# Grouped attention's queries: VectorE sums the next unit ahead of scaling this one, with two buffers of squares

### What does this kernel compute?

```python
# x: (16, 56, 256); Wq: (256, 16 heads * 128)
q = (hidden_states @ Wq).reshape(B, S, N_HEADS, HEAD_DIM)
q = rms_norm(q, q_norm_w)      # w * (q * rsqrt(mean(q*q) + 1e-6))
...
scores = einsum('bqhd,bkhd->bhqk', q, k) * HEAD_DIM ** -0.5
```

### Which lines change?

VectorE's loop is cut into two helpers. It now takes the sum and the mean of unit u, then the scaling of unit u-1. The squares get a second buffer, and ScalarE's wait for the sum goes back by one unit. The products, the power, the turns, the copies and all shapes stay.

```diff
-        sq = sb(nc, ctx, "gq_sq", [PT, 512])
+        sq = sb(nc, ctx, "gq_sq", [PT, 2, 512])
...
                 if u < QUADS:
                     act.wait_ge(s.product, u + 1)
-                    if u >= 1:
-                        act.wait_ge(s.ssq, u)
-                    nc.scalar.square(sq[:], ps[0:PT, u % 4, :]).then_inc(s.squared, 1)
+                    if u >= 2:
+                        act.wait_ge(s.ssq, u - 1)
+                    nc.scalar.square(sq[:, u % 2], ps[0:PT, u % 4, :]).then_inc(s.squared, 1)
...
-            for u in range(QUADS):
+            def sums(u):
                 if u == QUADS // 2:
                     dve.wait_ge(pre.w_high, 1)
                     nc.vector.tensor_tensor(k.wk_split[:, 1], wraw[:], k.wk_split[:, 0], ALU.subtract).then_inc(pre.w_split, 1)
                 dve.wait_ge(s.squared, u + 1)
                 if u >= 2:
                     dve.wait_ge(s.mean, u - 1)
-                nc.vector.tensor_reduce(ssq[:, u % 2, :], quad(sq[:]), AX.X, ALU.add).then_inc(s.ssq, 1)
+                nc.vector.tensor_reduce(ssq[:, u % 2, :], quad(sq[:, u % 2]), AX.X, ALU.add).then_inc(s.ssq, 1)
                 dve.wait_ge(s.ssq, u + 1)
                 if u >= 2:
                     dve.wait_ge(s.rms, u - 1)
                 nc.vector.tensor_scalar(mean[:, u % 2, :], ssq[:, u % 2, :], 1.0 / XD, 1e-6, ALU.mult, ALU.add)\
                     .then_inc(s.mean, 1)
+
+            def scale(u):
                 dve.wait_ge(s.rms, u + 1)
                 if u >= 2:
                     dve.wait_ge(s.turned, u - 1)
                 nc.vector.tensor_tensor(quad(qn[:, u % 2, :]), quad(ps[0:PT, u % 4, :]),
                                         rms[:, u % 2, :].unsqueeze(2).broadcast_to([PT, 4, 128]), ALU.mult)\
                     .then_inc(s.normed, 1)
+
+            for u in range(QUADS + 1):
+                if u < QUADS:
+                    sums(u)
+                if u:
+                    scale(u - 1)
```

### What does the profiler show before the change?

The page is one execution under the profiler, slowest core; times in us unless marked ns, Lnnn a source line. Parts: engine busy times, 40 slices in busy tenths (PEclk is TensorE's granted clock), DMA queues, the critical chain, the costliest instruction groups (busy, mean ns, idle before and its releaser), DMA issues. The chain is left out here.

```text
span 3374.9 us, 44903 instructions
## 1 busy us (share of the span) xinstructions
PE 2965.1 (88%) x14908; PEld 2203.2 (65%) x14908; DVE 1893.8 (56%) x2952; ACT 1160.8 (34%) x1900; POOL 1207.5 (36%) x962
## 2 busy tenths in 40 slices
PE   6989998998989878859767859999999999999768
PEld 4548646653954564439433338888888888888665
DVE  5755865575666542222465537665656666666451
ACT  2232232223323221111122325555555545555330
POOL 1304232331423130023032446565655555554110
PEclk9899999999999989969878979999999999999979
DMA  1250043015003316668335221122212222221100
GB/s 41 69 147 8 13 122 95 14 55 149 20 21 111 106 57 279 269 226 302 135 112 177 84 101 62 62 83 62 77 63 71 74 65 72 72 77 44 38 39 11
DMA packets 256698, 311.13 MB, mean 92 GB/s; under 512 B 84560, under 2 KB 191008, under 8 KB 250672
## 3 DMA queue, kind: packets, MB, share of 16 engines
q1 hardware_dynamic: 195760, 193.44, 17.8%
q10 hardware_dynamic: 55920, 77.12, 7.1%
q0 software_dynamic: 4800, 37.63, 3.1%
HBM read 237.62 MB, written 73.29 MB: 92 GB/s over the span
## 5 line engine op out<-in xcount | busy, mean ns | idle before, releaser
L2248 POOL TENSOR_TENSOR gx_krms_sb<-gx_kmean_sb,minus_half_sb 125x4 f32<-125x4 f32 x192 | 193.8, 1009 | 439.8 <-DVE gx_kmean_sb L2295 439.8
L2116 PE MATMUL gx_ps_k<-ga_wk_sb,ga_piece_sb 128*125 128x512 f32 x1152 | 319.6, 416 | 7.6 <-PEq L1802 6.6
L2139 PE MATMUL gx_ps_s<-gx_khalf_sb,gx_qhalf_sb 128*112 128x500 f32 x1152 | 297.8, 404 | 28.5 <-issue 17.3
L2169 PE MATMUL gx_ps_o<-gx_pT_sb,gx_val_sb 125*128 125x224 f32 x1536 | 314.6, 355 | 0.1
L2309 DVE TENSOR_REDUCE gx_negmax_sb<-gx_ps_s 112x1 f32<-112x1500 f32 x128 | 220.2, 1720 | 155.2 <-PE gx_ps_s L2139 155.1
L2169 PEld LDWEIGHTS gx_ps_o<-gx_pT_sb,gx_val_sb 125*128 125x128 f32 x1536 | 280.7, 190 | 0.4 <-ACT gx_pT_sb L2195 0.3
L2139 PEld LDWEIGHTS gx_ps_s<-gx_khalf_sb,gx_qhalf_sb 128*112 128x112 f32 x1152 | 197.7, 178 | 82.4 <-issue 24.1
L2268 POOL TENSOR_TENSOR gx_khalf_sb<-gx_kT_sb,gx_khalf_sb 128x1500 fp32r<-128x1500 f32 x64 | 217.0, 3391 | 81.4 <-ACT gx_khalf_sb L2235 81.4
L2116 PEld LDWEIGHTS gx_ps_k<-ga_wk_sb,ga_piece_sb 128*125 128x125 f32 x1152 | 207.8, 190 | 46.8 <-issue 6.9
L473 PE MATMUL gv_psv<-gv_wv_sb,gv_vraw_sb 128*128 128x512 f32 x480 | 225.7, 618 | 14.2 <-ACT gv_vstage_sb L481 12.1
L2293 DVE TENSOR_REDUCE gx_kssq_sb<-gx_ksq_sb 125x4 f32<-125x512 f32 x192 | 131.6, 685 | 186.5 <-ACT gx_ksq_sb L2204 185.0
(11 more groups left out here) (324 smaller groups left out, 5778.7 us busy)
## 6 DMA issues: line engine op xcount, KB each, us to landing
gx_val_sb<-values_hbm SPq DMA_DIRECT2D x64, 768.0 KB, 4.7
values_hbm<-gv_vstage_sb ACTq DMA_DIRECT2D x120, 256.0 KB, 2.1
ca_kv_sb<-c_ctx SPq DMA_DIRECT2D x16, 1536.0 KB, 10.7
ca_kvT_sb<-c_ctxT SPq DMA_DIRECT2D x16, 1500.0 KB, 15.2
ga_raw_sb<-x_ctxT SPq DMA_DIRECT2D x48, 500.0 KB, 5.4
gv_vraw_sb<-c_pieces ACTq DMA_DIRECT2D x60, 256.0 KB, 2.7
values_hbm<-fm_vstage_sb ACTq DMA_DIRECT2D x44, 256.0 KB, 2.4
scratch_q<-gq_qT_sb SPq DMA_DIRECT2D x8, 896.0 KB, 3.6
```

The costliest lines, as they stand in the source:

```text
L2116: last = nc.tensor.matmul(ps_k[0:KT, tile % 2, :], piece[:, slot, a, c, lo:lo + KT], wk[:, b, c, :], start=((c, a, b) == terms[0]), stop=( ...
L2139: last = nc.tensor.matmul(ps_s[0:PT, b, 0:KS], qhalf[:, j, of_q, 2 * h:2 * h + 2, :], khalf[:, h // 2 % 2, of_k, b * KS:(b + 1) * KS], sta ...
L2169: last = nc.tensor.matmul(ps_o[:, 0, 0:2 * PT], val[0:KT, h // 2 % 2, x, :], pT[:, x], start=(x == 0), stop=(x == NKT - 1))
L2248: nc.gpsimd.tensor_tensor(krms[:, tile % 2], kmean[:, tile % 2], k.minus_half[0:KT, 0:4], ALU.pow)\
```

### How long did it take before?

| What | Value |
|---|---|
| Median of 3 runs | 3387.16 us (3377.94 to 3389.99) |
| Profiled execution, its own time | 3377.04 us |
| Span of its trace | 3374.9 us |
| Mean granted TensorE clock | 0.938 |
| Busy over the span: TensorE | 2965.1 us (88%) |
| VectorE | 1893.8 us (56%) |
| ScalarE | 1160.8 us (34%) |
| GpSimd | 1207.5 us (36%) |
| First and last start of the scaling (L1907) | 1867.1 and 1951.5 us |

### What did the forecast say?

The prediction took the bound to pass from the VectorE and GpSimd loop to TensorE: 0.29 to 0.4 us gained over 30 steady units, 8 to 12 us, giving 3377 us, range 3364 to 3390.

### Faster or slower?

New time over old: 0.9966, so close to no change.

The changed kernel took 3376.19 us (median of 20 runs, 3367.24 to 3386.43) beside 3388.60 us for the kernel before (median of 20 runs). The ratio is 0.9966, with a 95% interval of 0.9957 to 0.9975, so the gain lies between 8.5 and 14.6 us.

A forecast was written before the change was run, and what follows sets the result against it.

The forecast's parts named there:

- The loop that was broken: Stage's 32 units: sum 0.675, mean about 0.2, power 1.007, scaling 0.69 us on VectorE and GpSimd set the 2.60 us period.
- The new bound: In the stage's steady units TensorE sets the pace, a turn every 2.2 us; a unit gains 0.29 to 0.4 us.
- The second buffer: In the stage's loop, a second buffer of squares lets ScalarE square ahead of the sum; no separate size given.
- The hole in the middle: At the middle unit, GpSimd's split ahead of a power leaves TensorE idle 3.84 us; running ahead hides at most 1 us.
- The way to slower: Mean beside GpSimd held up, 0.5 us more a unit less 0.3 gained: about 3393 us; chance of over 0.5% slower 0.05.

### Why the time was near the forecast, and which step behind it failed

**The main cause.** The gain comes from the new order of VectorE's work. In the kernel before, VectorE took sum and mean, waited for GpSimd's power, and scaled, in one loop of 2.606 us a unit; it sat idle 35.8 us in the stage for the power. Taking the next unit's sum and mean ahead of the scaling puts VectorE's work into that wait, which falls to 2.5 us, and the unit to 2.267 us. The 22 steady units give 7.5 us, the stage as a whole 9.7 us (84.36 to 74.63 us from the first scaling to the last). The measured ratio of 0.9966 (0.9957 to 0.9975) means 8.5 to 14.6 us, and the stage's 9.7 lie within it; the medians lie 12.4 us apart, and the 2.7 us beyond the stage aren't resolved from the scatter of single executions. With the new order alone and one buffer of squares the kernel took 3375.23 us beside 3387.52 us, and the stage 74.46 us: the order is the whole cause.

**The loop that was broken: right.** The prediction named sum, mean, power and scaling as the loop. With the power computed twice per unit in the changed kernel, the steady unit stayed at 2.268 us: the power no longer counts in it.

**The new bound: this step failed.** The prediction said that what sets the pace passes from VectorE and GpSimd to TensorE, whose own work it put at 2.2 to 2.32 us a unit, for a gain of 0.29 to 0.4 us. The gain was 0.339 us, but TensorE's work is 2.105 us: with the turns put one unit later and a fifth bank, and no work taken away, every steady unit took 2.105 us, with TensorE busy 25.00 of 25.00 us, and the whole kernel 3365.98 us beside 3387.52 before. What holds the changed kernel at 2.267 us is a new wait. VectorE takes its work in order, and the sum of the next unit now stands ahead of this unit's scaling. So a turn waits for its scaling, that for the next unit's sum, that for its square, and that for the next unit's product; the product after it stands behind the turn in TensorE's queue. From a square's start to the turn that it holds up are 2.17 us (1886.25 to 1888.42), from there over the product to the next square of this loop 2.36 (to 1890.78); the 4.53 us for two units are twice 2.267, seen as starts 2.1 and 2.4 us apart in turn. That the size came out was luck: this loop happens to lie inside the bounds that were taken for TensorE.

**The second buffer: given a part that it doesn't have.** The prediction had it let ScalarE square ahead of the sum, as a part of the mechanism. With two buffers of squares and VectorE's old order the time was the same: 3388.71 us, ratio 1.0007 (0.9992 to 1.0022), unit 2.607 us, idle time for the power 37.9 us. In the new order the sum has read the one buffer (1885.14) well before the next product lets ScalarE square (1886.25), so a second is not needed.

**The hole in the middle: right in that it stays.** At the middle unit, where VectorE and GpSimd also split data for the next stage, the prediction kept the delay and let running ahead hide at most 1 us of it. The five differences between scalings around it, less five steady units, were 16.59 - 5 x 2.606 = 3.6 us before and 15.20 - 5 x 2.267 = 3.9 us after, so running ahead hid nothing of it. The scaling that could have gone ahead now stands behind a mean that took 2.08 us and not 0.17 beside GpSimd's split, and TensorE's four products after the hole took 3.28 us and not 1.88. In the kernel before they took 3.22 us as well, but the units right behind the hole were back at 2.61 and 2.62 us, as its loop did not run over TensorE.

**The two ends: left out of the sum.** At the start the changed kernel lost 0.5 us: TensorE idled 2.69 us before its first turn, and the next four products took 3.58 us. In the kernel before TensorE idled 1.85 us there, and the products took 1.88 us. Slow products cost the old order nothing: with the second buffer alone TensorE idled 2.18 us there and the four products took 3.11 us, and the first three differences between scalings were 7.83 us together, beside 7.82 before. At the end 1.4 us came free, as the last unit's sum and mean are done before the scaling ahead of it.

**The way to slower: didn't come about.** The prediction feared that the mean, once it runs beside GpSimd's power, is held up in each unit. In steady state the power that starts at 1885.41 ends 1.0 us later, and the next mean comes at 1887.60 and takes 0.17 us as before. Only beside the splits is it stretched.

### What carries over to other kernels?

Putting the next unit's first half ahead of this unit's second half fills a wait, but in an engine's queue it also ties this unit to the next one's inputs. Ask which engine must now run one unit further ahead for that, and let it: here a turn one unit later, made with one bank more, brought the stage from 74.6 to 64.5 us, a little more than the reordering itself had brought (84.4 to 74.6). A buffer helps only where its wait ended last: two buffers of squares in the old order left the time at 3388.71 us. A busy engine need not be the bound: TensorE was busy 28.33 of 29.00 us in the changed kernel's steady state, and with the same work on it a unit still went from 2.267 to 2.105 us.

### What did the runs show of the hardware?

VectorE's mean over 112 x 4 numbers takes 0.17 us, and took 2.08 us at the middle unit, from 1912.80 to 1914.88, where GpSimd's power ended at 1913.03 and its split ran from 1913.00 to 1914.85. Just before, that power took 2.52 us and not 1.01, while VectorE subtracted two tiles (1910.95 to 1912.17). The Trainium skill, page "SBUF — State Buffer", section "Who interferes with whom", says that VectorE and GpSimd share a pair of ports as an exclusive lock, which a one-input operation such as this mean can take in a two-port mode and an operation with two SBUF inputs takes against GpSimd's reads. By that rule whoever issues first gets the pair, and the other waits for the whole of its operation. The trace agrees that each engine held the other up, but not with who went first: the power began 0.44 us ahead of the subtraction and ended 0.86 us behind it, and the mean, begun 0.20 us ahead of the split, ended only with it. Which mode the mean was in, no run shows.

TensorE's granted clock fell in this stage next to its idle times. The kernel before, at the start of its stage and behind its middle unit:

```profile
1867.86 0.61 PE L1850 MATMUL gq_pt<-ident_sb,gq_qn_sb 112*128 112x112 f32 x4 [1.85 <-DVE gq_qn_sb L1907]
1868.31 1.88 PE L1841 MATMUL gq_ps<-gq_w_sb,xnT_sb 128*112 128x512 f32 x4
...
1913.56 3.22 PE L1841 MATMUL gq_ps<-gq_w_sb,xnT_sb 128*112 128x512 f32 x4
```

Ahead of four products that took 3.2 to 3.6 us, partly at the lower level of 1.2 GHz, it had been idle 3.84 us (kernel before, middle; granted clock 0.86 from 1906 to 1917 us), 2.69 and 2.12 us (changed kernel, start and middle; 0.66 and 0.81). Behind idle times of 1.85 us (kernel before, start; 1.00) and 1.13 us (turns one unit later, middle; 1.00) the four products took 1.88 us, at 2.4 GHz. So slow products followed two idle times in the changed kernel, and none with the turns one unit later.
